# Six edits to an eight-block megakernel: blend weights, two layer-norm pipelines, load order, root engine and a later turn

### What does this kernel compute?

```
x = L0_attn_x
x = x + _layernorm(_L0_attn_ref(_layernorm(x), ...))   # RWKV-7 attention and its FFN
x = x + _layernorm(_L0_ffn_ref(_layernorm(x), ...))    # shared + 8 experts, top 2
x = x + _layernorm(_L1_attn_ref(_layernorm(x), ...))   # wave field
x = x + _layernorm(_L1_ffn_ref(_layernorm(x), ...))    # two local-attention layers
x = x + _layernorm(_L2_attn_ref(_layernorm(x), ...))   # SSM scan
x = x + _layernorm(_L2_ffn_ref(_layernorm(x), ...))    # 8 experts, top 2
x = x + _layernorm(_L3_attn_ref(_layernorm(x), ...))   # Mamba
x = x + _layernorm(_L3_ffn_ref(_layernorm(x), ...))    # attention over sequences, then 8 experts
```

```
xn = _ln(x, ln_attn_w, ln_attn_b)
dx = _shift(xn) - xn
xr = xn + dx * x_r        # and x_w, x_k, x_v, x_a, x_g
r = xr @ W_r              # and five more products
```

### What was edited?

Six edits in four functions.

1. `rwkv_arrays`: `blend` is gone. POOL splits the weights once: `past = W * x_n` and `W - past` (for six weights). PE multiplies the current tokens by one and the shifted tokens by the other and sums both in the bank, so each of six products is two. `pair` of PE waits for `padded_ready` instead of `mix_ready`, and once for `weights_split`.
2. `sorted_moe`: `turn_at` moves from +7 to +9 slots. It matters to moe0 alone, where the tail is turned; the pairs of `in_units` stay the same.
3. `sorted_moe`, `after_units`: ACT takes the root (`Sqrt`) and DVE a reciprocal (`root_shifted`, `invert`), in both sorted expert blocks; POOL issues its 32 gathers with nothing between them.
4. `local_layers`: SP issues the first QKV weight, tables and scales, then the first shifts, then the rest. PE waits for the first weight alone, DVE for the tables, and the wait for all stands ahead of the first scores.
5. `attention_over_sequences`, first stage: two pairs of banks, and DVE's copy of pair i-2 stands between the moments and the application of pair i. Loops are written out.
6. The same function, last stage: `ln2`'s rows of pair i-1 stand behind the add of pair i, and PE's turn of pair i-1 behind the projection of pair i.

```diff
+    def root_shifted(self, act, turn):
+        act.wait_ge(self.moments_ready, turn + 1)
+        act.activation(self.rstd[:], self.shifted[:], ACT.Sqrt).then_inc(self.rstd_ready, 1)
+
+    def invert(self, dve, turn):
+        dve.wait_ge(self.rstd_ready, turn + 1)
+        dve.reciprocal(self.rstd[:], self.rstd[:])
+        dve.drain()
...
-    in_units = [i for i in range(PAIRS) if turn_of_pair[i] + 8 < ALL_UNITS]
+    in_units = [i for i in range(PAIRS) if turn_of_pair[i] + 9 < ALL_UNITS]
...
-    scale_at, stream_at, keep_at, moments_at, fresh_at, turn_at = [later(n) for n in (-1, 2, 3, 4, 6, 7)]
+    scale_at, stream_at, keep_at, moments_at, fresh_at, turn_at = [later(n) for n in (-1, 2, 3, 4, 6, 9)]
...
             for i in after_units:
+                tail.of_branch.root_shifted(act, i)
                 keep_x(i)
+                tail.of_x.root_shifted(act, i)
                 if i + 1 < PAIRS:
                     scale_first(i + 1)
...
-                    gather(i, range(0, 2))
-                    if i - 2 in after_units:
-                        tail.of_x.power_shifted(pool, i - 2)
-                    gather(i, range(2, 6))
-                    tail.of_branch.power_shifted(pool, i - 1)
-                    gather(i, range(6, 8))
+                    gather(i, range(0, 8))
...
             def stream(i):
+                if i in after_units:
+                    tail.of_branch.invert(dve, i)
...
+                for i in range(PAIRS):
+                    ln1.norm.find_moments(dve, rows_of(i))
+                    if i >= 2:
+                        take(i - 2)
+                    ln1.dve_rows(dve, i, rows_of(i))
+                take(PAIRS - 2)
+                take(PAIRS - 1)
...
+                for i in range(PAIRS):
+                    add(i)
+                    if i > 0:
+                        ln2.dve_rows(dve, i - 1, rows_of(i - 1))
+                    ln2.norm.find_moments(dve, rows_of(i))
+                ln2.dve_rows(dve, PAIRS - 1, rows_of(PAIRS - 1))
...
-                    ln2.pe(pe, i)
+                    if i > 0:
+                        ln2.pe(pe, i - 1)
...
+            sp.dma_start(wqkv[:, 0], dram["local0_wqkv"]).then_inc(first_in, 16)
+            for l in range(LAYERS):
+                sp.dma_start(tables[:, l], dram["rotary"]).then_inc(tables_in, 16)
...
             sp.wait_ge(cleared, 1)
             shift(0)
             shift(1)
+            sp.dma_start(ident16[:], dram["identity16"]).then_inc(weights_in, 16)
...
-            pe.wait_ge(weights_in, 16 * loads)
+            pe.wait_ge(first_in, 16)
...
-                pe.wait_ge(mix_ready, i + 1)
+                pe.wait_ge(padded_ready, i + 1)
+                now, past = padded[:, :, 1:], padded[:, :, 0:SEQ]
+
+                def mixed(out, of_now, of_past):
...
+                    out = out.rearrange("p (j t) -> p j t", j=2)
+                    pe.matmul(out, of_now, now, start=True, stop=False)
+                    return pe.matmul(out, of_past, past, start=False, stop=True)
...
+            def split_weights():
...
+                pool.wait_ge(weights_in, 16 * 4)
+                for kind, n in mix_of.items():
...
+                    pool.tensor_tensor(past, whole, cols[:, 2 + n:3 + n].broadcast_to([P, past.shape[1]]), ALU.mult)
+                pool.drain()
+                for whole, past in ((wide[:, 0:4, :], wide_past), (low, low_past)):
+                    pool.tensor_tensor(whole[:], whole[:], past[:], ALU.subtract)
...
-            def blend(i):
-                dve.wait_ge(padded_ready, i + 1)
...
-                dve.tensor_tensor(delta[:], padded[:, :, 0:SEQ], padded[:, :, 1:], ALU.subtract)
-                dve.drain()
-                for n in range(6):
-                    dve.scalar_tensor_tensor(mix[:, n], delta[:], cols[:, 2 + n:3 + n], padded[:, :, 1:],
-                                             ALU.mult, ALU.add)
```

More of the change, by code:

```diff
@@ L1363, in pair, with rows_of @@
                     dve.drain()
-                    rows = lambda r: core.normed[:, i * PT + r, :]
-                    ln2.norm.find_moments(dve, rows)
-                    ln2.dve_rows(dve, i, rows)
-                with dve.Fori(0, PAIRS - 1) as i:
-                    pair(i, True)
-                pair(PAIRS - 1, False)
+                def rows_of(i):
+                    return lambda r: core.normed[:, i * PT + r, :]
+                for i in range(PAIRS):
+                    add(i)
[3 more added lines that the diff above has]
+                ln2.dve_rows(dve, PAIRS - 1, rows_of(PAIRS - 1))
             @block.gpsimd
@@ L2647, in _ @@
             shift(1)
+            sp.dma_start(ident16[:], dram["identity16"]).then_inc(weights_in, 16)
+            sp.dma_start(masks[:], dram["window"]).then_inc(weights_in, 16)
+            for l in range(LAYERS):
+                for to, what in ((wqkv, "wqkv"), (wo, "wo"), (w1, "w1"), (w2, "w2"), (cols, "cols")):
+                    if not (l == 0 and what == "wqkv"):
+                        sp.dma_start(to[:, l], dram[f"local{l}_{what}"]).then_inc(weights_in, 16)
             for s in range(2 * STEPS):
@@ L3641, in pair @@
                     else:
[L3642 to L3643 removed]
+                        last = mixed(bank[:], wide[:, part_of[kind], :], wide_past[:, part_of[kind], :])
                     last.then_inc(up, 1)
```

112 lines of the change are left out of this document (53 added, 59 removed).

### What did one profiled run look like?

One profiled execution on the slowest core, in us unless ns is written; L12 is line 12 of the kernel. 1 busy time (PEld: TensorE's weight loads), 2 busy tenths in 40 slices (PEclk: granted clock), 3 DMA queues, 4 the chain that ended last, 5 costly groups with the idle time before them and its releaser, 6 DMA issues. The chain is left out here.

```text
span 3742.5 us, 57528 instructions
## 1 busy us (share of the span) xinstructions
PE 2876.5 (77%) x17216; PEld 1918.5 (51%) x17281; DVE 2203.9 (59%) x5694; ACT 1915.9 (51%) x4554; POOL 1498.5 (40%) x1451
## 2 busy tenths in 40 slices
PE   4548996679854868999999968999468278596798
PEld 1115773458842535555565525555368234354576
DVE  6866884640235667667788736666403458784344
ACT  4436662525534157778877737777146256011232
POOL 1002220215232278778888724444253433363000
PEclk8778997779976689999999979999689689697799
DMA  3450002135731010000000014444467222000000
GB/s 63 72 87 3 11 6 79 46 102 148 218 96 38 1 62 18 14 18 18 14 18 18 11 46 119 127 126 121 134 177 222 60 67 77 2 1 0 25 0 23
DMA packets 198730, 232.62 MB, mean 62 GB/s; under 512 B 26481, under 2 KB 161378, under 8 KB 198114
## 3 DMA queue, kind: packets, MB, share of 16 engines
q1 hardware_dynamic: 183778, 206.70, 20.1%
q0 software_dynamic: 8192, 16.79, 1.5%
q10 hardware_dynamic: 6528, 6.29, 1.2%
HBM read 165.26 MB, written 40.36 MB: 55 GB/s over the span
## 5 line engine op out<-in xcount | busy, mean ns | idle before, releaser
L2961 POOL TENSOR_TENSOR local_size<-local_size,local_half_powers 128x8 f32<-128x8 f32 x128 | 258.3, 2018 | 18.8 <-issue 0.2
L2671 PE MATMUL bank<-local_wqkv,local_shifted 128*128 128x512 f32 x384 | 217.5, 651 | 22.0 <-DMA local_shifted<-normed_t 19.1
L1067 DVE TENSOR_TENSOR moe_outs<-bank,moe_record 128x128 f32<-128x128 f32 x160 | 46.4, 291 | 310.7 <-PE bank L763 308.7
L843 ACT ACTIVATE moe_hid<-bank,moe_record 128x128 f32<-128x128 f32 x640 | 182.4, 368 | 83.7 <-PE bank L750 83.0
L1581 POOL TENSOR_TENSOR ssm_decay<-ssm_decay,ssm_future 128x1024 f32<-128x1024 f32 x64 | 137.8, 2154 | 211.8 <-DMA ssm_decay<-ssm_sums_of 211.8
L119 POOL TENSOR_TENSOR branch_norm_shifted<-branch_norm_moments,eps 128x4 f32<-128x4 f32 x48 | 9.5, 199 | 465.9 <-DVE branch_norm_moments L112 465.6
L4039 POOL TENSOR_TENSOR rwkv_added<-rwkv_values_of,rwkv_rows_of 128x256 f32<-128x256 f32 x128 | 80.1, 626 | 287.3 <-PE bank L4014 204.4
L883 POOL DMA_INDIRECT moe_found<-moe_sorted_outs,moe_slots x128 | 122.7, 959 | 162.5 <-DMA moe_sorted_outs<-moe_outs 89.7
L2852 ACT ACTIVATE local_probs<-bank,local_peak 128x128 f32<-128x128 f32 x512 | 184.0, 400 | 4.9 <-issue 2.6
L875 POOL DMA_INDIRECT moe_sorted_rows<-normed,moe_slots x128 | 123.3, 963 | 155.9 <-DMA moe_sorted_rows<-normed,moe_slots 80.9
L750 PE MATMUL bank<-moe_rows_t,moe_record 128*128 128x128 f32 x1280 | 178.7, 285 | 0.0
(11 more groups left out here) (584 smaller groups left out, 8292.0 us busy)
## 6 DMA issues: line engine op xcount, KB each, us to landing
moe_record<-in_moe_records_dram SPq DMA_DIRECT2D x160, 322.0 KB, 3.6
ssm_decay<-ssm_sums_of SPq DMA_DIRECT2D x64, 768.0 KB, 5.0
mamba_decay<-mamba_sums_of SPq DMA_DIRECT2D x16, 768.0 KB, 5.1
moe_sorted_rows<-moe_found SPq DMA_DIRECT2D x20, 512.0 KB, 6.2
moe_rows_in<-moe_sorted_rows SPq DMA_DIRECT2D x80, 128.0 KB, 3.4
moe_sorted_outs<-moe_outs SPq DMA_DIRECT2D x80, 128.0 KB, 3.7
local_across<-local_values SPq DMA_DIRECT2D x64, 128.0 KB, 2.4
rwkv_kept<-rwkv_keep SPq DMA_DIRECT2D x8, 768.0 KB, 13.6
```

The costliest lines, as they stand in the source:

```text
L843: last = act.activation(hid[:, k % 2, f, :], hbank[k % 2][:, f * UNIT:(f + 1) * UNIT], ACT.Gelu_apprx_tanh, bias=record[:, k, B1 + f:B1 + ...
L2671: pe.matmul(bank[:], shifted[:, at, t * P:(t + 1) * P], wqkv[:, of // 2 // PAIRS, part * INNER:(part + 1) * INNER], start=True, stop=True) ...
L2961: pool.tensor_tensor(part, part, half_powers[:], ALU.pow).then_inc(scaled, 1)
```

### What were the times without the change?

| | us |
|---|---|
| median of 3 runs | 3740.45 (3738.25 to 3742.74) |
| the profiled execution, its own time | 3744.29 |
| its span | 3742.5 |
| PE busy | 2876.5 (77%) |
| DVE busy | 2203.9 (59%) |
| ACT busy | 1915.9 (51%) |
| POOL busy | 1498.5 (40%) |

### Faster or slower?

Faster: a run takes 2.5% less time than it did.

| | us |
|---|---|
| median of 4 runs | 3647.26 (3638.40 to 3649.48) |
| before, median of 4 runs | 3740.11 (3738.25 to 3742.74) |
| ratio, with its 95% interval | 0.9747 (0.9729 to 0.9764) |
| predicted | 3660 (3640 to 3688) |
| the profiled execution, its own time and span | 3638.4, 3636.6 |

The kernel is 92.9 us faster by the medians. The table goes by stages.

A forecast was written before the change was run, and what follows sets the result against it. No engine is busy throughout, so chains of waits bind, with DVE pacing the RWKV arrays. Seven terms sum to 82.3 us off the profiled 3744.3 or the median 3740.45, giving 3660, range 3640 to 3688.

The forecast's parts named there:

- the forecast's own case: Whole kernel: the seven terms sum to 82.3 us off, giving 3660 (3650 to 3678); chance 0.60.
- seven terms: RWKV arrays 17, moe0's units 16, two tails 7.5 each, local start 8.3, QKV 4, projection 22 us off.
- "more" rival: Turn saves all, both attention stages at full clock, RWKV, tails and local loads gain more: 3646 us; chance 0.10.
- RWKV arrays, 17 forecast: DVE's mixing goes, then ACT's lengths bind: 2.4 us per pair, six pairs 14.2, first two 3; range 14 to 19.
- The rival that PE takes over: RWKV arrays: PE's split products set a period of 41 us against 29.5, kernel 3771; chance 0.01.
- moe0's units, 16 forecast: Turn two slots later: 5.2 us from each of three stalls, 1.6 from a fourth, less 1.5; range 8 to 18.
- Tails, 7.5 each forecast: moe0 and moe2: uninterrupted gathers bring pair 7's mix 6.6 us earlier, shorter root waits 1.1; ranges from 5 to 8.5 and 9.5.
- Local start, 8.3 forecast: Local layers: reordered loads let PE start at 1321 instead of 1329.19; range 6 to 9.5 us.
- QKV stage, 4 forecast: Attention's first stage: PE's round at low clock gives 0, full clock 6.3; middle 4 us, range 0 to 7.
- the case that I gave 6.3: QKV stage at full clock: DVE's norm with POOL's root, some 3.9 us, sets the pace, gaining 7 x 0.9.
- Projection stage, 22 forecast: Attention's last stage: chain cut in two, period 7.8 to 4.5 us, less 1 for the end; 19 to 26.
- low-clock rival: PE stays at low clock in the last block: QKV gains 0, projection 19, kernel 3667 us; chance 0.15.

The follow-up runs named there:

- now_only: The changed kernel without the product with the shifted tokens, so PE does half of the twelve products; 3647.96 us, one execution and no ratio.
- one_5_6: The kernel before with edits 5 and 6 (both stages of the attention over sequences) alone; 3706.42 us, ratio 0.9906.

### Why was the prediction right, and where its terms were not?

The forecast was 3660 and 3647 came. That is inside the stated range (3640 to 3688), but below the 3650 to 3678 that I gave to the forecast's own case. All seven terms are there, in the places named, and no stage lost. The "more" rival's 3646 is nearer to the number, and its reason is partly right (both attention stages at the full clock), while its share for moe0 is not. Some of the nearness is luck: five terms were too small by 14.8 us together, two too large by 4.9.

Three sums of the prediction don't come out as written. Six pairs at 169.89 - 167.4 are 14.9, not 14.2. The low ends of the seven terms add up to 57, not 52. And a landing at 1321.3 is 7.9 before 1329.19, not 8.3. None moves the forecast by more than 1 us.

**RWKV arrays, 17 forecast, 19.5.** The reason was right: a period of 27.3 (27.2 forecast), idle 3.77 us for ACT's lengths (2.5 to 4). Two steps failed against each other. The period before is not 29.53 but 31 on average, since two or three pairs in each execution are long; the earlier trace rows show a short one. That makes 3.3 to 3.8 per pair instead of 2.4. And the first two pairs gave nothing where I put 3: `padded` of the second came at 37.72 against 37.31. The price on PE was rightly zero from the second pair on, but not in the first: there now_only shows 5.1 us for the added products, which is where my 3 went. The rival that PE takes over was wrong in its sign for the other pairs: with less PE work they were longer.

**moe0's units, 16 forecast, 12.1.** I let the later wait of 1.43 fall into the same pause, 5.2 for each stall. It stayed (1.53), and each stall gave 3.8, two units. 3 x 3.8 + 1.6 = 13.0, where PE's waits for `fresh` fell by 12.7 and the waits for ACT rose by 3.5. The single profile's 15.3 would have hidden that.

**Tails, 7.5 each forecast, 8.5 and 10.6.** The first sum is right with a wrong split, as shown: the step that failed took the mix of pair 7 as waiting for the gathers, while the row has no wait. Of moe0's 8.0 between the two profiles 5.3 lie up to that mix, 1.2 behind it and 1.4 on the way into the next block. moe2's was beyond my range: 5.7 up to the last mix, 1.2 behind it, and 3.9 in a place that I had not priced, again the way into the next block (below). The added table load was absorbed: it ran at 1070.34 to 1071.62, and the first root came 2.3 us later. These rows show no drain around a load: in the arrays one begins 0.10 us behind the activation of `padded` and Ln follows it at once (175.84, 177.13), so the 1.38 us that the Trainium skill, "ScalarE: Activation LUTs", section "What ACT_TABLE_LOAD costs", adds to a load are not in these rows.

**Local start, 8.3 forecast, 7.3.** Right, a little large, since the wait is still for the shifts. The wait for all weights ahead of the scores costs nothing.

**QKV stage, 4 forecast, 7.8.** Here the reason was wrong. I took PE's round at the low clock as the bound before, from two pairs whose 4.80 it happened to fill, and then the middle between the clock's two levels. But the period was 4.81 also at pairs with the product at the full clock: DVE's chain set it, and the change took the copy, 0.9 a pair, out of that chain. PE's clock matters only in that at the low level its round, 4.7 in the first two pairs after, would have been the next bound; from the third pair on it is at the full one (stretch 0.79 against 0.67). With DVE's period of 3.9 that is the case that I gave 6.3.

**Projection stage, 22 forecast, 26.4.** The reason was right, the size was between two levels. PE's half is at the full clock (0.88 against 0.62), so 3.89 holds and not 4.5 between the two. That was the term's faster end, 26. Of the low-clock rival nothing is left: one_5_6 shows it without any other edit.

### What carries over to other kernels?

Where an engine stands in a loop at two clock levels, take the period from all turns of the loop, not from one: the turn that one copies may be the short one. A row without a wait names its own engine as the late one, and the row before it is the one to read next. A pause of an engine that is filled by moving a step later gives back just the work that moves into it, so many units of so much, and waits that stand behind the pause stay. Work in a tail may be free if a transfer's latency opens the tail with idle engines: one pair taken out of the units, by one number in a condition, was worth as much as a whole edit here.

### What did the runs show of the hardware that was not expected?

POOL comes late to the barrier after its last instruction. Before, its last power ended at 2992.22 and it passed the barrier 6.39 us after; DVE, done at 2993.63, waited 5.02:

```profile
2998.61 0.10 POOL L2027 MEMSET mamba_rms_eps<- 128x4 f32 x1 [6.39 <-POOLq L64]
```
```profile
2998.65 0.87 DVE L2296 BATCH_NORM_STATS2 mamba_rms_parts<-normed 128x6 f32<-128x128 f32 x4 [5.02 <-PEq L64]
```

After, POOL has been done for 13.7 us, and DVE waits 1.13:

```profile
2929.06 0.87 DVE L2312 BATCH_NORM_STATS2 mamba_rms_parts<-normed 128x6 f32<-128x128 f32 x4 [1.13 <-PEq L64]
```

In every profile with the roots on POOL the wait is 5.02, with roots on ACT 1.1. That POOL has some 5 us of its own to do at a block's end is argued from these rows, not shown.

ACT's issue of the same two DMAs took from 1.9 to 3.1 us (`k`) and from 1.28 to 2.4 (`w`) in pairs of the kernel before, with nothing in the code between them; the slow ones stood at and behind SP's issue of the store of `keep`, as told above. And a product of two passes took 2.07 us behind a wait of 2.2 to 4.7 us in some pairs, and 1.12 in others, at the same place of the program: the clock that a short wait leaves behind is not the same in each turn.
